# Third attention layer of a graph network: four tiles without runs and four empty slots behind the edge tiles in place of eight tiles

## What was changed

```diff
+def tiles_in_front(front, late, gaps=0):
+    order, mid = [(1, t) for t in range(front)], TR - front - late
+    for t in range(TR - 1):
+        order.append((0, t))
+        if -(-(t + 1) * mid // (TR - 1)) > -(-t * mid // (TR - 1)):
+            order.append((1, sum(r for r, _ in order)))
+    return order + [(1, t) for t in range(TR - late, TR)] + [None] * gaps + [(0, TR - 1)]
+
+
+SPARSE = tiles_in_front(1, 4, 4)
...
-        self.first = first
+        self.first, self.begin = first, first - 5
...
-        if H and tick == 0:
+        if H and tick == self.begin:
...
-        if tick == 0:
+        if tick == self.begin:
...
-def layer_phase(nc, S, tag, node, edge):
+def layer_phase(nc, S, tag, node, edge, first=5):
...
-        edges = Edges(nc, S, s, heads=..., first=5, slots=node.get("slots", ORDER), **edge)
+        edges = Edges(nc, S, s, heads=..., first=first, slots=node.get("slots", ORDER), **edge)
...
-        layer_phase(nc, S, "l5", dict(kind="l3a", ..., second=(T["X3"], out)),
+        layer_phase(nc, S, "l5", dict(kind="l3a", ..., second=(T["X3"], out), slots=SPARSE),
```

More of the change, by code:

```diff
@@ L2821, in batch_stats @@
         last.then_inc(self.s_bs, 1)
-def layer_phase(nc, S, tag, node, edge):
+def layer_phase(nc, S, tag, node, edge, first=5):
     with Scope(nc, tag) as s:
-        edges = Edges(nc, S, s, heads=0 if node["kind"] == "gcn" else node.get("heads", HEADS), first=5, slots=node.get("slots", ORDER), **edge)
+        edges = Edges(nc, S, s, heads=0 if node["kind"] == "gcn" else node.get("heads", HEADS), first=first, slots=node.get("slots", ORDER), **edge)
         edges.loops = node["kind"] in ("l3a", "l3b")
@@ L2950, in gnn_kernel @@
             batch_norm_phase(nc, S, T)
-        layer_phase(nc, S, "l5", dict(kind="l3a", rows=T["HA"], rw=RW, weight=S["w_L3b"], out=T["HBT"], flags=T["BARE"], second=(T["X3"], out)),
+        layer_phase(nc, S, "l5", dict(kind="l3a", rows=T["HA"], rw=RW, weight=S["w_L3b"], out=T["HBT"], flags=T["BARE"], second=(T["X3"], out), slots=SPARSE),
                     dict(table=T["HA"], tw=RW, index=S["nsrc32"], acc=T["GSUMS"]))
```

## The computation

```python
src = concat([edge_index[0], arange(N)]); dst = concat([edge_index[1], arange(N)])
def _gat(x, src, dst, W, a_src, a_dst, b, heads, ch, concat):
    h = (x @ W).reshape(n, heads, ch)
    es = (h * a_src).sum(-1); ed = (h * a_dst).sum(-1)
    e = leaky_relu(es[src] + ed[dst], SLOPE)
    m = segment_max(e, dst); w = exp(e - m[dst])
    den = segment_sum(w, dst); alpha = w / den[dst]
    out = segment_sum(h[src] * alpha[:, :, None], dst)
    ...
h = _gat(x, src, dst, W1, a1_src, a1_dst, b1, HEADS, HID, True)   # the layer changed ("l5")
h = relu(_layernorm(h, ln_g, ln_b))
out = _gat(h, src, dst, W2, a2_src, a2_dst, b2, 1, D_OUT, False)  # only its h @ W2 is made in "l5"
...
x = _layernorm(x + out)
```

## Baseline

| what | before |
|---|---|
| median of three runs | 6664.29 us (6656.97 to 6670.38) |
| profiled execution, its own time | 6659.72 us |
| span of the profile | 6658.0 us, 75458 instructions |
| TensorE (PE) busy | 4332.3 us, 65% |
| VectorE (DVE) busy | 4683.5 us, 70% |
| ScalarE (ACT) busy | 3121.1 us, 47% |
| GpSimd (POOL) busy | 3879.5 us, 58% |

### Profiler output for the unedited kernel

How to read it: one execution, slowest core, us unless ns; L and a number is a source line. 1 busy time by engine, 2 the same in 40 slices (tenths; PEclk the granted TensorE clock), 3 DMA queues, 4 the chain that set the end, 5 groups by cost and what they waited for, 6 DMA issues and landing times. The chain is left out here.

```text
span 6658.0 us, 75458 instructions
## 1 busy us (share of the span) xinstructions
PE 4332.3 (65%) x19189; PEld 3135.6 (47%) x19189; DVE 4683.5 (70%) x15403; ACT 3121.1 (47%) x6788; POOL 3879.5 (58%) x3139
## 2 busy tenths in 40 slices
PE   3568884028886688669956666997899478780000
PEld 1247773027775566457722222555777355560000
DVE  6635554635554666499869997786888799966776
ACT  0023331014333444378836565675777377782333
POOL 4757776747886566666255433650111578856776
PEclk9779997569998899889977887998999788895555
DMA  8744445954443777689869897997999577766665
GB/s 304 287 118 77 80 79 127 361 195 80 78 77 54 244 261 256 199 296 340 283 219 310 306 305 251 358 377 264 343 345 342 197 282 283 280 222 219 230 235 195
DMA packets 616396, 1558.35 MB, mean 234 GB/s; under 512 B 126988, under 2 KB 283090, under 8 KB 599038
## 3 DMA queue, kind: packets, MB, share of 16 engines
q1 hardware_dynamic: 430270, 1159.75, 49.5%
q0 software_dynamic: 185696, 393.77, 21.8%
HBM read 794.19 MB, written 811.66 MB: 241 GB/s over the span
## 5 line engine op out<-in xcount | busy, mean ns | idle before, releaser
L849 POOL DMA_INDIRECT NS<-e_tot,e_idx x392 | 657.0, 1676 | 255.1 <-ACT e_tot L1112 95.6
L1794 POOL DMA_INDIRECT l_eg<-HBT,k_nsrc x392 | 473.0, 1207 | 356.5 <-DVEq L2019 127.3
L983 DVE TENSOR_SCALAR e_eq<-e_pk,z_skey 128x128 f32<-128x128 f32 x588 | 203.6, 346 | 608.8 <-DMA NS<-e_tot,e_idx 576.4
L1247 POOL DMA_INDIRECT XH<-n_o,z_home x392 | 384.1, 980 | 266.1 <-DVE n_o L1309 157.7
L2400 PE MATMUL l_pm<-k_w_L3b,l_zt 128*128 128x258 f32 x1568 | 408.6, 420 | 121.0 <-ACT l_o L2459 114.9
L1271 PE MATMUL n_pm<-z_w_L1a,n_zt 128*128 128x264 f32 x1568 | 403.1, 410 | 102.1 <-DVE n_o L1309 92.2
L2374 PE MATMUL l_ps<-l_a,k_ident 128*128 128x512 f32 x392 | 285.1, 817 | 237.1 <-DVE l_a L2652 210.2
L2538 ACT ACTIVATE l_a<-l_a,l_eshare 128x64 f32<-128x64 f32 (+1 forms) x980 | 280.5, 373 | 310.6 <-DVE l_eshare L2056 189.0
L2014 DVE SCALAR_TENSOR_TENSOR l_erun<-l_erun,k_same,l_eg 128x260 f32<-128x260 f32 (+2 forms) x880 | 418.1, 475 | 5.0 <-DVE l_erun L2014 1.5
L2400 PEld LDWEIGHTS l_pm<-k_w_L3b,l_zt 128*128 128x128 f32 x1568 | 324.5, 212 | 181.9 <-issue 130.0
L2729 DVE BATCH_NORM_STATS2 l_bs<-l_a 128x6 f32<-128x256 f32 x1016 | 402.6, 412 | 1.2
(11 more groups left out here) (443 smaller groups left out, 13329.2 us busy)
## 6 DMA issues: line engine op xcount, KB each, us to landing
HBT<-l_o SPq DMA_DIRECT2D x196, 528.0 KB
l_a<-HBT SPq DMA_DIRECT2D x156, 528.0 KB
GSUMS<-l_erun SPq DMA_DIRECT2D x72, 1056.0 KB, 4.4
NS<-z_zero SPq DMA_DIRECT2D x100, 520.0 KB
l_a<-XH SPq DMA_DIRECT2D x98, 528.0 KB
HA<-n_o SPq DMA_DIRECT2D x98, 528.0 KB
l_a<-HA SPq DMA_DIRECT2D x98, 528.0 KB
X<-l_z SPq DMA_DIRECT2D x98, 520.0 KB
```

The costliest lines, as they stand in the source:

```text
L849: pool.indirect_dma_start(out=nodes, out_offset=bass.IndirectOffsetOnAxis(ap=idx[q % DEEP][:, k:k + 1], axis=0), in_=tot[q % 2][:, k, :], ...
L1247: pool.indirect_dma_start(out=T["XH"], out_offset=bass.IndirectOffsetOnAxis(ap=S["home32"][:, col:col + 1], axis=0), in_=o[t % RO][:, j, : ...
L1794: pool.indirect_dma_start(out=self.g[b % self.ng][:, k, :], out_offset=None, in_=self.table, in_offset=bass.IndirectOffsetOnAxis(ap=self.i ...
```

## Expected

VectorE was taken to bound the edge stretch, TensorE the stretch from the join's gather on. With 22 us more, 21 us less and perhaps a few us off root waits, it forecast 1 us faster: 6663 us, between 6648 and 6679.

## Timing with the edit

New time over old: 1.0020, so close to no change.

The changed kernel takes 6675.82 us (median of 24 runs, 6653.56 to 6692.54) against 6663.42 us before (25 runs beside them). The ratio is 1.0020 with a 95% interval of 1.0012 to 1.0029: it is slower by some 13 us, and the interval allows 8 to 19 us.

A forecast was written before the change was run, and what follows sets the result against it.

The forecast's parts named there:

- The edge stretch grows by VectorE work, 21 us, at 94% busy 22 us: Edge stretch, VectorE: four more tiles' statistics add 9 us, three more moved tiles' sums and statistics 12 us.
- The more even order may take a few us from the 35.5 us of waits for roots: Edge stretch: VectorE's 35.5 us of waiting for GpSimd's roots may shrink by a few us.
- The end comes 21 us sooner after the join: After the join, where TensorE sets the pace: four tiles fewer at 5.3 us each, 21 us saved.
- The empty slots cost nothing themselves: Layer's end: the last tile's 11 us of VectorE work fits while ScalarE and TensorE have five tiles, 26 us.
- The way named for the other side: After the join: last pair held up, TensorE idles, 21 us not gained, 6684 us; slower by over 0.2% had chance 0.19.

## Review

### Why the prediction was wrong

In this part the *edge stretch* runs from the layer's first gather of edge rows to where VectorE can only wait for the join's gather, and the *join stretch* from there to the last eviction.

**The main cause.** The kernel is slower, 13 us by the ratio of 1.0020, because each tile that crossed into the edge stretch cost more there than it gave back behind the join. In the edge stretch GpSimd has little room beside VectorE, and a moved tile that crosses brings scatters and a root to GpSimd too. The stretch grew by 28.3 us: 14.3 us are VectorE's own additional work, 14.0 us are additional idle time, and VectorE's waits for roots in GpSimd's queue grew by 15.0 us, from 35.5 to 50.5. With three quarters of the moved tiles' scatters left out, those waits are gone in both orders, the two stretches differ by 13.3 us, and the two layers take the same time (748.0 and 748.6 us). Crossing tiles lose time without any empty slot: with two tiles crossed and none empty, the kernel was slower by a ratio of 1.0010 (1.0002 to 1.0019). The empty slots come second, with the 6.7 us told below.

The layer's account in the two profiles: the stretch came out 28.3 us longer where 22 was forecast, and the join stretch 9.8 us shorter where 21 was, which makes the layer 18.6 us longer. That is at the upper end of what the whole kernels allow, 8 to 19 us. Outside the layer the code is the same, but its time varies between profiles: the layer's first gather comes at 5222.1 us before and 5219.5 us after, and between 5219.5 and 5248.2 us in all nine.

**"The edge stretch grows by VectorE work, 21 us, at 94% busy 22 us": the step that failed.** What crosses was named rightly, four tiles' statistics and three moved tiles' sums. But the stretch was priced by VectorE alone, and VectorE's waits for GpSimd were put at nothing or less. GpSimd was busy only 77% of it (516.8 of 666.9 us), which read like room. It had little: its 385 instructions also have about 0.3 us between them, 89 us by these two rows of its waits before (us in total, times, longest), which brings it to 91%:

```profile
POOL l_eg L1794 <- issue: 54.1, 187, 0.3
POOL out_dram L2346 <- issue: 34.8, 122, 0.3
```

In the remaining 9% GpSimd waited for VectorE and ScalarE, some 58 us, so the two queues hold each other up in turn and neither is full by itself. The changed order put 17 more instructions and 34.2 us more busy time of GpSimd into the stretch, a third of it (11.5 us) because the same 196 gathers took longer. The Trainium skill, page "Perfetto Trace Analysis", section "Identifying the Most-Contended Engine", calls the occupancy percentage of GpSimd a fair measure of how close it is to its limit; here the measurement differs, since removing scatters from an engine 77% busy took 38 us from a stretch of 667.

The term of VectorE's own work was off the other way, 14.3 us in place of 21. The sum of durations was near: added up one by one, the durations of all of VectorE's instructions in the stretch grew by some 23 us. But neighbouring instructions overlap, so their durations don't add up to busy time: four statistics of 0.41 us each, back to back, take 1.39 us and not 1.64. This miss alone would have made the kernel faster than forecast.

**"The more even order may take a few us from the 35.5 us of waits for roots": wrong in sign.** They rose to 50.5 us. With two tiles moved they rose to 45.7 us. Putting the roots in front of the gathers of their tick left them at 51.4 us; taking scatters away removed them. So it is GpSimd's load; whether some other order would help was not tried. (Region 0 tiles follow each other directly 7 times in the list before and 3 times in the new one, not 8 and 4.)

**"The end comes 21 us sooner after the join": right but for the empty slots.** From VectorE's first instruction of the join to the last eviction it is 110.8 us before and 96.6 us after. These 14.2 us are the four tiles, 21 us, less the 6.7 us of the next point. The join itself came later than the forecast has it: VectorE waited 6.3 us for its gather in place of 1.8. GpSimd's queue explains little of that, since from the last write of sums to the join it took 11.8 us in place of 11.3; VectorE had 4 us less of other work in the meantime.

**"The empty slots cost nothing themselves": wrong.** The argument looked at whether the last tile's shifts arrive in time, and they did. It left out what ScalarE's program order does: with four empty ticks the last tile's normalisation stands behind all evictions of the tiles in front, so nothing overlaps its normalisation, turn and product. TensorE idled 2.65 us and then ran at a lower clock, and the last tile took 12.0 us in place of 5.3. With the empty slots alone, no tile moved, the join stretch grew by 14.3 us and the kernel took 1.0015 times as long. The two halves of the change do not add: alone, the empty slots also make ScalarE wait 4.9 us for the last pair's shifts, and at the end of the changed kernel that wait is not there. With the empty slots put in front of the four late tiles, the last tile follows without a hole, but TensorE waits 7.9 us earlier on, and the kernel was no faster for it (ratio 1.0028 to the kernel before).

**The way named for the other side** (the join's chain or GpSimd's scatters let TensorE idle, none of the 21 us gained, 6684 us) held part of the truth: GpSimd's queue was the cause, but ahead of the join and not behind it, and two thirds of the gain behind the join were kept.

### What to carry to other kernels

Before you move work from a drained end into a full stretch, price it on every engine that it touches, and count the gaps between an engine's instructions as taken: a queue of short instructions that is 77% busy can be the one that others wait for. A tile taken off the end saves its time on the engine that sets the end; moved forward, it costs its time on whichever engine sets the pace there, with everything it drags along. An empty slot in a pipeline written tick by tick issues nothing, but puts the next tile's early stages behind the last tile's late ones in the program order of each engine.

### What the runs showed of the hardware

At the end of the changed layer, in front of the last tile, TensorE's granted clock fell though TensorE had idled only 2.65 us. Four transposes that took 0.66 us at 6007.9 took 1.11 us at 6009.0, and the last product of 16 matmuls took 5.87 us where the one of the same tile size in the stream took 3.65 us. Windows of the changed kernel ahead of and across that point:

```profile
5995.00:6005.00 10.00, 9.91 (x48) 7.64 (x46) 0.00 (x0) 4.12 (x8) 0.00 (x0) 1.00 0.27 109
6005.00:6018.00 13.00, 8.42 (x26) 5.79 (x26) 0.00 (x0) 5.39 (x11) 0.00 (x0) 0.74 0.10 42
```

The granted clock is 1.00 (2.4 GHz) in the first and 0.74 over the second, a mixture of 2.4 and 1.2 GHz. So at least 2.2 us of the 6.7 us that the empty slots cost there, those of the product, are the slower clock and not the lack of overlap. When it fell differs from run to run: after the same 2.65 us of idling, with most scatters left out, all transposes still took 0.66 us and the product 5.25 us; with the roots first, all transposes took 1.11 us and the product 6.60 us. In the kernel before, where TensorE does not idle at the end, the clock stays at 1.00 to the last product.

GpSimd's scatter of one column of a moved tile took 0.97 us at the quiet end of the layer before, and between 0.97 and 3.68 us, 1.27 in the mean, in the edge stretch after. So its price there can't be read from the quiet end.

Durations of neighbouring VectorE instructions overlap: in the edge stretch before they add up to some 765 us, and VectorE is busy 620.8 us of it.
